# Two-layer transformer on one core: the first and last passes as written-out lists, new orders inside the loops, two additions moved to GpSimd

## The chip, the cores and the metric

One Trainium2 chip, one core. The metric is the device time of one execution in microseconds (us). Three runs of the kernel before gave 437.34, 437.37 and 436.63, median 437.34. Five engines work side by side, each on its own list of instructions: TensorE (PE, with its weight loads shown apart as PEld), VectorE (DVE), ScalarE (ACT), GpSimd (POOL) and SyncE (SP), which here only issues DMAs. They wait for each other by semaphores.

## The reference, cut to what matters

The input is x of 8 images, 256 tokens and 128 features, in float32. First comes a dilated attention without weights (every second token of each segment of 128, 16 heads of 8), added to x, then a layer norm. Then come two layers of a second transformer, each over the same 8 images (as 2 sequences of 1024 tokens in the original code, here taken as it is given, 8 by 256):

```
h = shift_token(x);  q, k, v = split(h @ wqkv)             # 8 heads of 64
q, k = rotary(l2norm(q) * qs, l2norm(k) * ks)
x = x + local_attention(q, k, v) @ wo                      # windows of 64, masked
h = layernorm(shift_token(x)) * lg + lb
a, g = split(h @ w1 + b1);  x = x + (a * gelu(g)) @ w2 + b2
...
out = layernorm(x_in + x)                                   # the last layer norm
```

## The kernel before, in words

**Items.** A work item n is one image in one layer, so there are 16 (STEPS = 16, image n mod 8). An item's two tiles of 128 tokens are called t = 0 and 1. Ahead of the items stands the dilated attention of all eight images (the functions whose names begin with a_). Its layer norm is placed into X by SP in two groups, images 0 to 2 and 3 to 7 (place_stream, line 365); items 0 to 2 need the first group, item 3 and later ones the second.

**Passes.** The items run as a software pipeline. Pass u works at the same time on item u (projection, rotation, norms of q and k), item p = u - 1 (scores, softmax), item o = u - 2 (second half of the attention, its output projection, the layer norm) and item f = u - 3 (feed-forward). Every engine has a function body(u, norm) that lists the steps of a pass in that engine's order; it is written once with `if exists(...)` around the steps, so the first and last passes are the same order with holes in it. walk (line 306) calls it: directly up to pass 2, as a hardware loop for passes 3 to 10 (eight times) and 11 to 14 (four times; norm is true there, for the last layer norm of image b = u - 11), and directly for 15 to 18. Two engines step off the pattern for pass 17 (ending, line 302).

**What waits for what.** A step starts when its engine has come to it in its list and its semaphores have arrived, so a late step holds everything behind it in the same list. The PSUM banks are few: bank_q, bank_k and bank_v hold the projections and then the feed-forward of an older item, bank_s the scores, bank_t0 and bank_t1 the transposes, bank_o the attention output, both output projections and, once, the shifted biases.

**The steps named below, by line.** PE: transpose_h 688, project 702 (three matmuls of 512 columns), transpose_q 722, transpose_k 737, scores 748 to 768, transpose_p 789, attend 806 and 809, transpose_o 821, project_o 830, transpose_h2 839, ffn_up 857, ffn_down 870, shift_of_biases 672 (24 narrow matmuls). DVE: rotate 1257 and 1260, sum_squares 1274 and 1279, row_min 1286, copy_qT 1291, copy_kT 1297, copy_paT 1303, invert_sums 1309, normalize_o 1319, add_attention 1331, rest_of_hT 1340, statistics 1346 to 1351, normalize_h2 1359, rest_of_h2T 1367, gate 1388, add_ffn 1395, norm_statistics 1405 to 1417, norm_output 1424; in the beginning a_softmax 1151 and 1155, a_shares 1176 to 1191, a_statistics 1201 to 1210, a_normalize 1216 (one instruction for each image and half: six for the first group, ten for the second). ACT: squares_of 1007, exps 1015, copy_qT 1022, copy_oT 1031, copy_v 1038, gelu_of 1046, copy_pT 1056, load_table 1063, round_h2T 1069, round_hT 1076; scaling and rounding of w1 1135 and 1139, round_wqkv 977. POOL: a_spread 467, rotary_tables 480, rest_of_wqkv 484, a_power 502, add_rotated 511, inverse_norms 519, normalize 527, reciprocal_deviation 534 and 536, deviation_of_output 540, add_bias 549, the rest of w1 585.

**The SP queue.** In its order: the loads, place_stream(0), then for each n the copies of V, the shift of the attention output by one token (416 to 419, the DMA that statistics waits for), the next V, and in the late passes the output. place_stream(1) stands behind body(2), and so behind `sp.wait_ge(s_o_ps[0], 1)`, the first attend(0, 0). transpose_h(3) waits for it. The SP list is not touched by the change.

**The beginning.** On PE the dilated attention runs to its end, then three waits for constants, then pass -1, 0, the shift of the biases, 1 and 2. On DVE a_shares(1) stands ahead of pass 0, a_statistics(1) ahead of pass 1 and a_normalize(1) ahead of pass 2. On POOL the rest of w1 and of the second layer's wqkv stands between passes 1 and 2.

## Time and profile before

| what | us |
|---|---|
| median of three runs | 437.34 |
| the profiled execution | 436.35 |
| its span, first to last instruction | 434.5 |
| dilated attention, to its last DVE instruction | 0 to 42.6 |
| passes -1 to 2 | 42.6 to 112.36 |
| passes 3 to 10, eight times | 112.36 to 277.68 |
| passes 11 to 14, four times | 277.68 to 365.62 |
| passes 15 to 18 | 365.62 to 434.5 |

The start of a pass is read here at the first transpose of transpose_o (line 821) on PE. The span leaves out 1.85 us of the profiled execution's time, ahead of the first instruction and behind the last. Busy time of an engine in a stretch says how full it is, and the waits between engines say who held whom.

### The profile page before, as it was taken

The page shows a single profiled execution, that of the slowest core. Times are in us where ns is not written, and L with a number is a line of the kernel's source. Part 1 is how long each engine was busy: PE and PEld are TensorE (multiplying, and loading weights), DVE is VectorE, ACT ScalarE, POOL GpSimd, SP SyncE. Part 2 cuts the span into 40 slices and gives each one's busy share as a digit, 9 for nine tenths or more (in the row PEclk, how much of TensorE's full clock was granted, in tenths as well). Part 3 has the DMA queues.
Part 4 walks back from the last instruction along what each step waited for, and adds up shares of the span by engine and source line. Part 5 has one row for each costly group of instructions (what it writes and reads, how often), then busy time and mean ns, then how long its engine had stood idle before and what let it go on. Part 6 is the DMA issues. An engine that isn't in the chain of part 4 may idle for free.

```text
span 434.5 us, 13221 instructions
## 1 busy us (share of the span) xinstructions
PE 380.1 (87%) x4450; PEld 318.6 (73%) x4450; DVE 356.6 (82%) x788; ACT 298.6 (69%) x909; POOL 299.9 (69%) x257
## 2 busy tenths in 40 slices
PE   8859579957899999999999999998989898989844
PEld 6646457636788888888797979797878787878733
DVE  2888647899798989898989898989898989895653
ACT  1755236815788888888888888878777787877611
POOL 5751195797869797887878787968686868784220
PEclk9986855986999999999999999999999999999978
DMA  5622020004121101112121112210202020202000
GB/s 173 223 54 40 2 72 2 25 2 111 45 56 37 54 36 54 61 34 78 33 60 42 48 42 90 73 50 32 72 30 72 30 72 30 63 32 64 20 6 25
DMA packets 25537, 23.29 MB, mean 54 GB/s; under 512 B 9595, under 2 KB 18469, under 8 KB 25509
## 3 DMA queue, kind: packets, MB, share of 16 engines
q1 hardware_dynamic: 25509, 22.93, 17.6%
q8 instruction: 16, 0.26, 0.3%
q14 instruction: 12, 0.10, 0.1%
HBM read 4.92 MB, written 1.05 MB: 14 GB/s over the span
## 4 chain that ended last, share of the span: by engine, by line
PE 46%; DVE 14%; issue 10%; POOL 7%; DMA 2%; SPq 2%; ACT 1%; DVEq 0%; POOLq 0%; ACTq 0%
PE banks L702 9%; PE banks L857 7%; PE banks L806 5%; PE banks L830 5%; PE banks L789 4%; PE banks L870 3%; PE banks L722 3%; PE banks L821 3%; DVE ss L1274 2%; DVE a_xn L1216 2%; PE banks L765 2%; POOL rnorm L519 2%; PE banks L737 2%; DVE rot_s L1260 2%; DVE o_sb L1319 2%
## 5 line engine op out<-in xcount | busy, mean ns | idle before, releaser
L519 POOL TENSOR_TENSOR rnorm<-ssf,minus_half 128x16 f32<-128x16 f32 x32 | 93.4, 2920 | 27.4 <-DVE ssf L1279 27.4
L1015 ACT ACTIVATE probs<-banks,smin 128x128 f32<-128x128 f32 x256 | 90.3, 373 | 9.2 <-DVE smin L1286 9.1
L511 POOL TENSOR_TENSOR qrot<-rot_c,rot_s 128x512 f32<-128x512 f32 x32 | 40.8, 1276 | 48.1 <-DVE rot_s L1260 48.1
L1015 ACT ACTIVATION_READ_ACCUMULATOR probs<-banks,smin 128x1 f32 x256 | 55.0, 215 | 0.0
L1007 ACT ACTIVATE squares<-banks 128x512 f32<-128x512 f32 x64 | 38.5, 601 | 18.8 <-DVE rot_s L1260 17.5
L702 PE MATMUL banks<-wqkv_hi,hT_hi 128*128 128x512 f32 (+1 forms) x96 | 44.6, 465 | 7.2 <-ACT V_next L1038 2.7
L1056 ACT ACTIVATE probsT<-banks 128x512 f32<-128x512 f32 x48 | 28.9, 602 | 28.9 <-PE banks L789 28.9
L1257 DVE TENSOR_TENSOR rot_c<-banks,rot_tab 128x512 f32<-128x512 f32 x64 | 43.9, 685 | 4.2 <-PE banks L702 4.2
L1260 DVE TENSOR_TENSOR rot_s<-banks,rot_tab 128x512 f32<-128x512 f32 x64 | 43.6, 681 | 0.0
L806 PEld LDWEIGHTS banks<-V,probsT 128*64 128x64 f32 x512 | 32.8, 137 | 12.4 <-issue 5.9
L511 POOL TENSOR_TENSOR krot<-rot_c,rot_s 128x512 f32<-128x512 f32 x32 | 41.3, 1290 | 0.0
L1046 ACT ACTIVATE wqkv_sb<-banks,b_sb 114x256 f32<-114x256 f32 (+1 forms) x48 | 22.6, 474 | 26.9 <-PE banks L857 25.6
L806 PE MATMUL banks<-V,probsT 128*64 128x64 f32 x512 | 38.1, 226 | 3.4 <-ACT probsT L1056 3.3
L1388 DVE SCALAR_TENSOR_TENSOR wqkv_sb<-banks,b_sb,wqkv_sb 114x256 f32<-114x256 f32 (+1 forms) x48 | 21.8, 479 | 23.0 <-ACT wqkv_sb L1046 23.0
L1274 DVE TENSOR_REDUCE ss<-squares 128x16 f32<-128x1024 f32 x32 | 38.7, 1210 | 2.1 <-issue 1.2
L789 PE MATMUL banks<-ident,probs 128*128 128x128 f32 x256 | 40.2, 280 | 0.0
L702 PE MATMUL banks<-wqkv_hi,hT_lo 128*128 128x512 f32 (+1 forms) x96 | 40.2, 418 | 0.0
L702 PE MATMUL banks<-wqkv_lo,hT_hi 128*128 128x512 f32 (+1 forms) x96 | 40.0, 416 | 0.0
L1286 DVE TENSOR_REDUCE smin<-banks 128x8 f32<-128x1024 f32 x32 | 38.3, 1196 | 0.1
L1063 ACT ACT_TABLE_LOAD x29 | 37.2, 1283 | 0.5
L830 PEld LDWEIGHTS banks<-wo_sb,oT 128*128 128x128 f32 x256 | 32.2, 192 | 6.3 <-issue 2.5
L830 PE MATMUL banks<-wo_sb,oT 128*128 128x128 f32 (+1 forms) x256 | 35.4, 281 | 1.5 <-DVE X L1395 0.6
(130 smaller groups left out, 1127.1 us busy)
## 6 DMA issues: line engine op xcount, KB each, us to landing
V<-V_next SPq DMA_DIRECT2D x32, 256.0 KB, 2.3
Vmix<-V_next SPq DMA_DIRECT2D x16, 128.0 KB, 2.4
Vmix<-V SPq DMA_DIRECT2D x16, 128.0 KB, 2.4
wqkv_sb<-in_L_ffn_wqkv_dram SPq DMA_DIRECT2D x2, 768.0 KB, 9.3
xs<-X SPq DMA_DIRECT2D x12, 128.0 KB, 2.0
out_dram<-wqkv_sb SPq DMA_DIRECT2D x8, 128.0 KB, 1.9
x_parts<-x_parts SPq DMA_DIRECT2D x16, 56.0 KB, 2.1
X<-in_L_ffn_w_dram SPq DMA_DIRECT2D x2, 341.0 KB, 7.4
```

The lines of the kernel that those rows point to most:

```text
L511: nc.gpsimd.tensor_tensor((qrot, krot)[which][t][:, :], rot_c[t][:, which, :], rot_s[t][:, which, :], ALU.add).then_inc((s_qrot, s_krot)[w ...
L519: nc.gpsimd.tensor_tensor(rnorm[t][:, :], ssf[t][:, :], minus_half[:, :], ALU.pow).then_inc(s_rnorm[t], 1)
L702: last = nc.tensor.matmul(bank[:, :], h[:, P * t:P * t + P], w[:, bass.ds(layer(n), 1), which, :].rearrange("p o n -> p (o n)"), start=(i ...
L789: last = nc.tensor.transpose(bank[:, P * j:P * j + P], probs[t][:, 4 * half + j, :], ident[:, :])
L806: nc.tensor.matmul(bank_o[64:P, cols], probsT[:, SLOT[h], 64:P], (V1 if t else V0)[:, cols], start=True, stop=True)
L830: last = nc.tensor.matmul(bank_o[:, 0:DIM], oT[:, j, :], wo_sb[:, bass.ds(layer(n), 1), j, :].rearrange("p o n -> p (o n)"), start=(j == 0 ...
L1007: nc.scalar.activation(squares[:, which, :], (bank_q, bank_k)[which][:, :], ACT.Square, scale=QK_SCALE ** -0.5).then_inc(done[t], 1)
L1015: last = nc.scalar.activation(probs[t][:, h, :], bank_s[:, half, P * (h % 4):P * (h % 4) + P], ACT.Exp, bias=smin[t][:, h:h + 1], scale=-1 ...
L1257: nc.vector.tensor_tensor(heads(rot_c[t][:, which, :]), heads(bank[:, :]), table[:, :, 2 * which, :].broadcast_to([P, HEADS, DH]), ALU.mult)
L1260: nc.vector.tensor_tensor(heads(rot_s[t][:, which, :]).rearrange(half, s=2), heads(bank[:, :]).rearrange(half, s=2)[:, :, ::-1, :], table[ ...
L1274: nc.vector.tensor_reduce(ss[:, :, 0:1], squares[:, :, :].rearrange("p w (h d) -> p (w h) d", d=DH), AX.X, ALU.add).then_inc(s_ss[t], 1)
L1286: nc.vector.tensor_reduce(smin[t][:, :], bank_s[:, :, :].rearrange("p a (h j) -> p (a h) j", j=P), AX.X, ALU.min).then_inc(s_smin[t], 1)
```

## The change

The list below is the diff, cut. The orders of the passes that the text speaks of stand in it; the semaphores are the same but for added waits where a step may now come before what it once stood behind.

```diff
-        def walk(eng, body, first=-1):
-            for u in range(first, FULL):
-                body(u, False)
+        def walk(eng, body, late):
             with eng.Fori(FULL, LAST_NORM) as u:
-                body(u, False)
+                body(u)
             with eng.Fori(LAST_NORM, STEPS - 1) as u:
-                body(u, True)
-            for u in range(STEPS - 1, STEPS + 3):
-                body(u, True)
+                late(u)
...
@@ gpsimd @@
+            def sum_with_input(b):
+                pool.wait_ge(x_ready, BATCH + STEPS - BATCH + b + 1)
+                if exists(b - 1):
+                    pool.wait_ge(s_fout, b)
+                nc.gpsimd.tensor_tensor(f_y[:, :, :], X[:, bass.ds(b, 1), :, :].rearrange(whole),
+                                        X[:, bass.ds(b + STEPS, 1), :, :].rearrange(whole), ALU.add).then_inc(s_fy, 1)
             def deviation_of_output(b):
+                pool.wait_ge(s_fmv, b + 1)
+                if exists(b - 1):
+                    pool.wait_ge(s_frstd, b)
+                nc.gpsimd.tensor_tensor(f_ve[:, :], f_mv[:, :, 1], eps[:, :], ALU.add).then_inc(s_fve, 1)
                 pool.wait_ge(s_fve, b + 1)
...
+            a_spread(0)
+            a_spread(1)
+            rotary_tables(0)
+            a_spread(2)
...
+            normalize(1, 0, 1)
+            rest_of_w1(0)
+            rest_of_w1(1)
+            add_rotated(1, 1, 0)
+            add_rotated(1, 1, 1)
+            rest_of_wqkv(1, 0)
+            inverse_norms(1, 1)
+            add_rotated(2, 0, 0)
+            normalize(1, 1, 0)
+            normalize(1, 1, 1)
+            add_rotated(2, 0, 1)
+            inverse_norms(2, 0)
+            rest_of_wqkv(1, 1)
+            normalize(2, 0, 0)
+            rest_of_wqkv(1, 2)
+            normalize(2, 0, 1)
+            add_rotated(2, 1, 0)
+            add_bias(0)
+            reciprocal_deviation(0)
+            inverse_norms(2, 1)
+            normalize(2, 1, 0)
+            add_rotated(2, 1, 1)
+            normalize(2, 1, 1)
+            walk(pool, body, late)
...
@@ tensor, passes 3 to 10 @@
+            def body(u):
+                transpose_q(p, 0)
+                transpose_k(p, 0)
+                transpose_o(o, 0)
+                transpose_p(o, 1, 0)
+                transpose_p(o, 1, 1)
+                project_o(o, 0)
+                scores(p, 0)
+                transpose_h2(f)
+                attend(o, 1)
+                ffn_up(f, 0)
+                ffn_up(f, 1)
+                ffn_up(f, 2)
+                transpose_q(p, 1)
+                project(u, 0, 0)
+                project(u, 0, 1)
+                project(u, 0, 2)
+                transpose_k(p, 1)
+                transpose_o(o, 1)
+                ffn_down(f)
...
@@ tensor, beginning @@
+            a_values(6)
+            transpose_h(0)
+            project(0, 0, 0)
...
+            transpose_h(1)
+            a_values(7)
+            project(1, 0, 0)
+            project(1, 0, 1)
+            project(1, 0, 2)
+            transpose_k(0, 0)
+            transpose_q(0, 0)
             shift_of_biases()
...
+            project(2, 0, 1)
+            attend(0, 0)
+            project(2, 0, 0)
...
@@ scalar, beginning @@
+            squares_of(1, 0, 0)
+            scale_w1(0)
+            scale_w1(1)
+            round_w1(0)
+            round_w1(1)
+            round_wqkv(1, 0)
+            copy_v(1, 1)
+            squares_of(1, 0, 1)
...
@@ scalar, end @@
+            load_table(ACT.Exp, 27)
+            copy_qT(15)
+            exps(15, 0, 0)
+            copy_oT(14, 1)
+            exps(15, 0, 1)
+            copy_pT(15, 0, 0)
+            copy_pT(15, 0, 1)
+            exps(15, 1, 0)
+            copy_oT(15, 0)
+            exps(15, 1, 1)
...
@@ vector @@
             def norm_statistics(b):
-                nc.vector.tensor_tensor(f_y[:, :, :], X[:, bass.ds(b, 1), :, :].rearrange(whole),
-                                        X[:, bass.ds(b + STEPS, 1), :, :].rearrange(whole), ALU.add).then_inc(s_fy, 1)
                 dve.wait_ge(s_fy, b + 1)
...
-                nc.vector.memset(f_ve[:, :], EPS)
+                nc.vector.memset(ve_wait[:, :], 0.0)
...
-                dve.wait_ge(s_fmv, b + 1)
-                nc.vector.tensor_scalar(f_ve[:, :], f_mv[:, :, 1], EPS, None, ALU.add).then_inc(s_fve, 1)
...
+            def late(u):
+                invert_sums(o, 1)
+                rest_of_h2T(f)
+                row_min(p, 0)
+                gate(f, (0,))
+                gate(f, (1,))
+                gate(f, (2,))
...
+            sum_squares(0, 1)
             a_shares(1)
+            rotate(1, 0, 0)
...
+            a_statistics(1)
+            sum_squares(1, 0)
+            row_min(0, 0)
+            a_normalize(1)
+            copy_kT(0, 1)
+            rotate(1, 1, 0)
...
+            add_ffn(14)
+            statistics(15)
+            norm_statistics(6)
+            normalize_h2(15)
+            rest_of_h2T(15)
+            norm_output(6)
+            gate(15, (0,))
```

## Rows read from the trace of the kernel before

**Rows 1.** The head of the page.

```profile
span 434.5 us, 13221 instructions
```

**Rows 2.** Busy by stretch: its length; PE, PEld, DVE, ACT, POOL; PE clock, DMA.

```profile
0.00:42.60 42.60, 33.63 (x451) 25.54 (x452) 31.63 (x63) 21.80 (x41) 20.97 (x35) 0.88 0.43 125
42.60:82.90 40.30, 31.05 (x235) 23.42 (x235) 27.10 (x68) 19.10 (x48) 23.69 (x16) 0.70 0.07 21
82.90:112.36 29.46, 19.63 (x219) 15.45 (x217) 26.99 (x43) 14.54 (x54) 23.67 (x19) 0.83 0.24 60
```

**Rows 3.** The same view for the eight passes and for the four late ones.

```profile
112.36:277.68 165.32, 160.80 (x1969) 139.02 (x1969) 145.57 (x305) 136.51 (x430) 132.06 (x104) 1.00 0.16 51
277.68:365.62 87.94, 82.12 (x985) 69.98 (x985) 79.56 (x187) 68.03 (x217) 69.14 (x57) 1.00 0.16 50
```

**Rows 4.** Waits: one row of passes 3 to 10, one of 11 to 14.

```profile
PE banks L821 <- DVE o_sb L1319: 5.3, 9, 1.4
...
DVE wqkv_sb L1388 <- ACT wqkv_sb L1046: 5.3, 4, 1.3
```

**Rows 5.** The chain that ended last, 83 to 112 us: start, length, step.

```profile
83.03 0.70 DVE o_sb L1319
...
89.63 9.08 DVE a_xn L1216 x8
...
98.72 0.65 SPq L371
...
112.36 0.66 PE banks L821 x4
```

**Rows 6.** Groups of instructions of the whole span: busy us, mean ns; idle before.

```profile
L519 POOL TENSOR_TENSOR rnorm<-ssf,minus_half 128x16 f32<-128x16 f32 x32 | 93.4, 2920 | 27.4 <-DVE ssf L1279 27.4
L1015 ACT ACTIVATE probs<-banks,smin 128x128 f32<-128x128 f32 x256 | 90.3, 373 | 9.2 <-DVE smin L1286 9.1
...
L511 POOL TENSOR_TENSOR krot<-rot_c,rot_s 128x512 f32<-128x512 f32 x32 | 41.3, 1290 | 0.0
...
L1286 DVE TENSOR_REDUCE smin<-banks 128x8 f32<-128x1024 f32 x32 | 38.3, 1196 | 0.1
...
L527 POOL TENSOR_TENSOR krot<-krot,rnorm 128x512 f32<-128x512 f32 x32 | 33.4, 1044 | 2.3
...
L549 POOL TENSOR_TENSOR mask<-x_parts,b_sb 128x256 f32<-128x256 f32 x16 | 11.6, 724 | 0.0
...
L484 POOL TENSOR_TENSOR wqkv_lo<-wqkv_sb,wqkv_hi 128x512 fp32r<-128x512 f32 x6 | 7.5, 1265 | 0.0
```

**Rows 7.** Timeline: POOL's last norm of item 2; a_normalize alone, beside POOL; POOL then.

```profile
120.47 1.04 POOL L527 TENSOR_TENSOR krot<-krot,rnorm 128x512 f32<-128x512 f32 x1
...
36.83 0.34 DVE L1216 TENSOR_SCALAR a_xn<-a_y,a_mv,a_rstd 128x128 f32<-128x128 f32 x1
...
93.01 1.66 DVE L1216 TENSOR_SCALAR a_xn<-a_y,a_mv,a_rstd 128x128 f32<-128x128 f32 x1
...
92.97 1.62 POOL L585 TENSOR_TENSOR w_lo<-X,w_hi 128x682 fp32r<-128x682 f32 x1
```

**Rows 8.** Groups: the addition and the epsilon on DVE; timeline: norm_output beside line 549.

```profile
L1405 DVE TENSOR_TENSOR wqkv_sb<-X 128x256 f32 (+1 forms) x8 | 3.4, 422 | 0.1
...
L1417 DVE TENSOR_SCALAR f_ve<-f_mv 128x2 f32<-128x2 f32 x8 | 1.4, 170 | 0.3
...
421.89 0.99 DVE L1424 TENSOR_SCALAR wqkv_sb<-wqkv_sb,f_mv,f_rstd 128x128 f32<-128x128 f32 x2 [0.81 <-POOL f_rstd L540]
```

**Rows 9.** Timeline of the end: start, length, engine, step, idle before.

```profile
374.88 0.48 PE L702 MATMUL banks<-wqkv_hi,hT_hi 128*128 128x512 f32 x1
...
393.03 1.05 POOL L527 TENSOR_TENSOR qrot<-qrot,rnorm 128x512 f32<-128x512 f32 x1
...
414.23 0.29 DVE L1331 TENSOR_TENSOR x_parts<-banks,X 128x128 f32<-128x128 f32 x1 [0.37 <-PE banks L830]
...
423.27 0.56 PE L857 MATMUL banks<-h2T_lo,w_hi 128*114 128x256 f32 x1 [1.53 <-DVE h2T_lo L1367]
```

924 lines of the change are left out of this document (614 added, 310 removed).

## The prediction, written before the changed kernel had run

> **What bounds the kernel now.** I read the page first for the span of 434.5 us [rows 1], then busy time by stretch, then the waits, then the chain. The kernel is four kernels in a row, with different limits.
>
> In passes 3 to 10, 165.32 / 8 = 20.67 us each, PE is busy for 160.80 / 8 = 20.1 us [rows 3]. The reader is to see that little can be won here: 0.57 us a pass at most. The one wait of PE that shows is for normalize_o, ahead of transpose_o: 5.3 us in eight passes, 0.66 each [rows 4].
>
> In passes 11 to 14, 87.94 / 4 = 21.98 us each, DVE is busy for 79.56 / 4 = 19.9 us and PE for 82.12 / 4 = 20.5 us [rows 3]. A pass is 1.31 us longer than one without the last layer norm. DVE's one large wait is for the first gelu, 5.3 / 4 = 1.3 us a pass [rows 4]. So DVE's own list sets these passes, and the wait stands in it because nothing else was put there.
>
> Before pass 3 no engine is full. Of the first 42.6 us PE is busy for 33.6 and DVE for 31.6; of the next 40.3 PE for 31.1, DVE for 27.1, POOL for 23.7, with the granted clock at 0.70 on average, between the levels of 1.2 and 2.4 GHz [rows 2]. The last stretch is 29.46 us with PE busy for 19.6, DVE 27.0 and POOL 23.7 [rows 2]. There the chain says who holds whom: after attend(0, 0) (its normalize_o starts at 83.03) come 9.08 us of a_normalize(1), then at 98.72 the issue of the second placement, the placement itself, SP's steps for item 0, and at 112.36 pass 3 [rows 5].
>
> The end is one item's latency. From the first projection of item 15 at 374.88 to its last add_attention at 414.23 it is 39.35 us, and 20 us more to the end of the span [rows 9].
>
> **The change part by part.**
>
> *The last 30 us before pass 3.* a_normalize(1), ten instructions, moves from ahead of pass 2 to after row_min(0, 0), before attend(0, 0). So SP finds its input ready when attend(0, 0) has freed it, and places the second group some 15 us earlier than now; this placement is then off the chain. What is late next is POOL, whose list must still run: three inverse_norms at 2.92, three rest_of_wqkv at 1.27, four add_rotated at 1.29, six normalize at 1.04, add_bias and reciprocal_deviation (0.72 each by the row of add_bias) [rows 6]. That is 8.8 + 3.8 + 5.2 + 6.2 + 1.4 = 25.4 us. Pass 3 may start before this list ends: now POOL ends its last normalize of item 2 at 121.51 [rows 7], 9.15 us after 112.36. So 25.4 - 9.15 = 16.3 us after attend(0, 0) against 29.5 now, a gain of 13.2 if POOL never waits. It will wait: rest_of_wqkv and the rest of w1, which now stand together, are spread between norms, and DVE must bring each sum of squares. The lower bound is what a_normalize(1) alone gives back: 9.08 us for ten instructions of which one alone takes 0.34 [rows 7], so 9.08 - 3.4 = 5.7. I take 10, nearer to the POOL sum, since every other engine has less to do in that time.
>
> *The first 83 us.* rotary_tables(0) moves up on POOL to before a_spread(2) and waits for its tables; a_shares(1) moves behind the first item's rotations, so the 4 us that it holds them now go away; project(1, ...) goes ahead of the biases' shift. Against that, on ACT squares_of(1, 0, 1) now stands behind the scaling and rounding of w1, which wait for shift_of_biases on PE; sum_squares(1, 0) stands behind that on DVE, and in front of row_min(0, 0), a_normalize(1) and everything of item 0. Following the lists with the durations of now, attend(0, 0) comes within 1 us of where it is. I take 0, between 2 us lost and 3 gained.
>
> *Passes 3 to 10.* Transposes of q and k now come ahead of transpose_o, 0.9 us of work that covers the 0.66 us wait. But both transpose_p(o, 1, ...) go ahead of project_o and scores; the second needs all eight exponentials of that tile, about 3 us of ACT (8 x 0.373 [rows 6]) that start when copy_v is done, so some 0.4 us of PE's time is lost there. Net 0.25 a pass, 2.0 in eight. Bounds: 0.57 x 8 = 4.6 won (PE full), or 0.5 x 8 = 4 lost.
>
> *Passes 11 to 14.* Off DVE go the addition, 0.422, and the epsilon, 0.170 [rows 8]: 0.59 us. row_min(p, 0) moves ahead of the gates, 1.2 us of work [rows 6] into the 1.3 us wait for the gelu [rows 4]. Together 1.8 us, which would bring DVE to 20.2 and leave PE's 20.5 as the floor. POOL gets 0.72 (the row of add_bias, same shape [rows 6]) and 0.2 us more beside 69.14 / 4 = 17.3 busy [rows 3], which fits. I take 20.8 us a pass, 1.2 less: 4.8 in four. Bounds: 21.98 - 20.5 = 1.48, so 5.9, and 0.59 a pass less a DVE instruction held up by POOL's new one. What that costs is seen where norm_output ran beside add_bias: 0.99 us for the two instructions [rows 8], where one alone takes 0.34 (the same operation and shape in [rows 7]), so 0.3 to 0.4 us. That leaves 0.2 a pass, 0.8 in four.
>
> *The end.* Item 15's q norm comes at 394.08 [rows 9], 19.2 us after its first projection, and POOL sets that; it stays. Then, by the new lists: transpose and copy of q 1.1, exponentials of tile 0 with a copy between 3.5, scores 1.3, row_min 1.2, exponentials of tile 1 with a copy between 3.5, transpose_p 0.5, copy 0.6, second half of attend 0.5, normalize_o 0.7, transpose_o and copy 1.3, project_o and add_attention 1.5. That is 15.7, to 34.9 instead of 39.35: 4.4 less. What goes is row_min(15, 0) behind gates and row_min(15, 1) behind the last-norm steps. In the tail rest_of_h2T(15) moves ahead of norm_output(6): PE waited 1.53 us for it [rows 9]. The last image pays for the move to GpSimd, with no cover left: 0.72 instead of 0.42, and a second handoff, 0.4 in all. Net 4.4 + 1.5 - 0.4 = 5.5; bounds 2 and 8.
>
> **Sum.** 10 + 0 + 2.0 + 4.8 + 5.5 = 22.3 us off the profiled execution's 436.35, which gives 414.0; that execution lies 1.0 under the median, so 415.0 for a median.
>
> **The port that DVE and GpSimd share.** a_normalize takes 0.34 us alone and 1.66 beside a rest_of_w1 of 1.62: each starts with a GpSimd instruction and ends with it [rows 7]. So the ten instructions cost 9.08 us because POOL had its long additions and subtractions at that time. The Trainium skill (SBUF — State Buffer, "SBUF: two separate sides") says that the two engines share one pair of ports, held for a whole instruction by whichever starts first, and that a DVE instruction in a 2-port mode, or with two SBUF inputs, needs it. By that rule the trace's pairs are the general case, and every step moved to GpSimd is a new instruction that can hold DVE.
>
> **The rivals.**
>
> A: the pair meets again. In the new list a_normalize(1) runs just when POOL comes out of inverse_norms(1, 0) with its normalize and w1 steps. If each of the ten again waits for one of them, the 5.7 us are not won but moved ahead of attend(0, 0). For: POOL's list is dense there. Against: a pow of 2.92 us lies in that place too. 415.0 + 5.7 = 420.7, with the late passes at their lower bound 424.7. Chance 0.2. This is what the skill's rule speaks for.
>
> B: the loops do not move, since their orders exchange one wait for another: 415.0 + 2.0 + 4.8 = 421.8. Chance 0.15.
>
> C: POOL's sum holds and PE's floor is reached: 3 more at the start, 2.6 more in the eight passes, 1 more in the late ones, 1 at the end: 407.4. Chance 0.12.
>
> D, slower: transpose_p(o, 1, 1) holds PE. It stands ahead of project_o, scores and attend in each of twelve passes. If it waits for ACT by more than 22.3 / 12 = 1.9 us a pass, all is given back; that needs the exponentials of tile 1 to start 1.5 us later than now. At 2.5 us, of which 0.4 is in the sum already, it is 415.0 + 12 x 2.1 = 440.2. Against: ACT is busy for 136.51 / 165.32 = 83% only [rows 3]. Chance 0.04.
>
> E: the orders do little anywhere, because the waits between lists, not their order, set the time: within 1 us of now, 437. Chance 0.03.
>
> My forecast has 0.46. **Numbers.** 415.0 us; 405 to 427 holds the forecast with its bounds, A, B and C. Two runs of this kernel differ by up to 0.2%, which is what can be told from no change. Faster by more than 0.2%: 0.93 (the forecast, A, B, C); within: 0.03 (E); slower: 0.04 (D).
>
> **What would show it.** Right: a_normalize(1) ends before attend(0, 0), the second placement follows it at once, and pass 3 starts near 102; passes of 20.4 and 20.8; the last add_attention some 35 us after item 15's first projection. Wrong: a_xn above 1 us each (A); PE waiting for probs at line 789 (D); pass 3 after 107 (start mis-sized); a late pass above 21.5, with POOL's new addition ahead of a waiting normalize.

## The result, and the profile after

The changed kernel takes 415.89 us (median of four runs, 415.47 to 417.82), the kernel before 437.36 in the same session (436.63 to 437.86): a ratio of 0.951, 95% interval 0.948 to 0.955. The profiled run is the slowest of the four, with a span of 415.9 us; the spans of the other three are some 2 us shorter. A second profile of the same kernel has a span of 411.9 us and is called the reference run below. Two of the six runs of x_end_old, 430.63 and 430.66 us, count as slow and stand in no time given for it here.

The head of the page, to be held against [rows 1], and its first part, busy time by engine:

```profile
span 415.9 us, 13243 instructions
## 1 busy us (share of the span) xinstructions
PE 377.8 (91%) x4450; PEld 317.2 (76%) x4450; DVE 345.6 (83%) x772; ACT 298.5 (72%) x909; POOL 307.1 (74%) x273
```

Where the time went is best read from one mark for each item, the transpose_h on PE that starts it (line 749 of the changed kernel, 688 before). The timeline of PE, start and length, the marks of items 3 and 4:

```profile
99.25 0.44 PE L749 MATMUL banks<-ident,X 128*128 128x128 f32 x2
...
119.34 0.44 PE L749 MATMUL banks<-ident,xs 128*128 128x128 f32 x2
```

The same marks in all the profiles, in us. "Pass 3" runs from the mark of item 3 to that of item 4 and so on; "end" is from the mark of item 15 to the end of the span.

| kernel | item 3 at | pass 3 | passes 4-10, each | pass 11 | passes 12-14, each | end | span |
|---|---|---|---|---|---|---|---|
| before | 110.48 | 21.61 | 20.67 | 21.61 | 22.11 | 69.81 | 434.5 |
| after | 99.25 | 20.09 | 20.77 | 21.04 | 20.65 | 68.15 | 415.9 |
| after, reference run | 97.31 | 20.10 | 20.76 | 21.01 | 20.69 | 66.07 | 411.9 |
| x_start_only | 97.0 | 23.38 | 20.67 | 21.61 | 22.10 | 70.87 | 423.8 |
| x_body_old | 97.1 | 25.64 | 20.67 | 21.75 | 20.69 | 69.03 | 420.3 |
| x_late_old | 97.2 | 20.10 | 20.75 | 26.62 | 26.24 | 70.15 | 438.0 |
| x_add_dve | 97.1 | 20.11 | 20.76 | 21.02 | 21.29 | 66.81 | 414.3 |
| x_end_old | 95.0 | 20.10 | 20.76 | 21.01 | 20.69 | 78.07 | 421.5 |
| x_end_old_sum | 97.5 | 20.09 | 20.76 | 21.02 | 20.66 | 71.00 | 416.9 |
| x_norm_early | 109.0 | 26.17 | 20.67 | 21.63 | 22.10 | 71.24 | 439.0 |
| x_norm_late | 103.5 | 20.08 | 20.77 | 21.00 | 20.65 | 68.22 | 420.2 |
| x_end_scores | 98.2 | 20.10 | 20.75 | 21.03 | 20.70 | 68.24 | 414.9 |
| x_end_late_ffn | 97.3 | 20.09 | 20.77 | 21.03 | 20.67 | 78.84 | 424.7 |
| x_end_free | 99.5 | 20.10 | 20.75 | 21.04 | 20.69 | 69.37 | 417.4 |

From before to the reference run the start gives 13.2 us, pass 3 1.5, passes 4 to 10 cost 0.7, passes 11 to 14 give 4.9 and the end 3.7: 22.6, which is 434.5 - 411.9. In the profiled run of the result it is 11.2, 1.5, -0.7, 4.9 and 1.7. With the same lists and TensorE's granted clock at 1.00 the passes repeat to 0.05 us from kernel to kernel. The clock is at 1.00 in nearly every pass of the table; it is 0.87 in pass 3 of x_body_old and of x_norm_early and about 0.9 in passes 12 to 14 of x_late_old. The start and the end don't repeat, and the two runs of one kernel differ there by 2 us each.

Busy time of the changed kernel by stretch, as in [rows 2, 3] (length; PE, PEld, DVE, ACT, POOL; granted clock, DMA):

```profile
42.60:70.88 28.28, 22.87 (x185) 17.91 (x184) 23.12 (x56) 14.27 (x27) 18.74 (x13) 0.80 0.09 29
70.88:99.25 28.37, 22.05 (x299) 17.43 (x298) 25.02 (x52) 19.55 (x73) 28.29 (x20) 1.00 0.23 55
...
99.25:264.75 165.50, 163.72 (x1972) 139.78 (x1968) 145.95 (x303) 136.58 (x431) 131.29 (x104) 1.00 0.17 52
264.75:347.75 83.00, 81.58 (x988) 68.94 (x984) 78.74 (x180) 68.24 (x219) 72.22 (x63) 1.00 0.17 53
```

In the last 28 us before pass 3 GpSimd is busy for 28.29 us of 28.37, and the chain of a_normalize and a placement [rows 5] is gone. That GpSimd's list now sets this stretch is not shown: TensorE waits for it 0.43 and 0.34 us there, and in the reference run not at all between attend(0, 0) and the mark of item 3, where TensorE itself is busy for 14.94 of 16.35 us:

```profile
80.96:97.31 16.35, 14.94 (x201) 12.14 (x201) 13.87 (x24) 11.31 (x40) 16.01 (x12) 1.00 0.39 95
```

The granted clock counts too: it is 1.00 in this stretch and was 0.83 in the last 29.46 us before [rows 2]. How much of the gain is the clock no run separates. In passes 3 to 10 PE is busy for 163.72 of 165.50 us, 99%.

The waits of passes 3 to 10 (total us, times, longest): the one for normalize_o ahead of transpose_o [rows 4] is no longer in the list, and the wait for probs ahead of transpose_p, rival D's, is 1.6 us in eight passes.

```profile
DVE wqkv_sb L1693 <- ACT wqkv_sb L1240: 6.0, 16, 0.6
...
PEld banks L854 <- ACT probs L1209: 1.6, 8, 0.2
```

And of passes 11 to 14, where [rows 4] had 5.3 us for the gelu:

```profile
DVE wqkv_sb L1693 <- ACT wqkv_sb L1240: 2.2, 8, 0.4
```

a_normalize(1) in the changed kernel: timelines of DVE (first and last of ten) and of SyncE's queue, where the second placement now goes out at once behind attend(0, 0):

```profile
72.44 0.34 DVE L1535 TENSOR_SCALAR a_xn<-a_y,a_mv,a_rstd 128x128 f32<-128x128 f32 x1
...
74.75 0.35 DVE L1535 TENSOR_SCALAR a_xn<-a_x,a_mv,a_rstd 128x128 f32<-128x128 f32 x1
...
82.32 2.75 SPq L363 DMA_DIRECT2D X<-a_xn  x4
```

The ten take 0.34 us each where they took up to 1.66 [rows 7], beside an inverse_norms(1, 0) of 2.90 us that starts at 72.06.

The end of the changed kernel in its profiled run, PE's first projection of item 15 and DVE's steps of items 13 to 15, to be held against [rows 9]:

```profile
357.00 0.50 PE L765 MATMUL banks<-wqkv_hi,hT_hi 128*128 128x512 f32 x1
...
381.26 0.42 DVE L1700 TENSOR_TENSOR X<-banks,mask 128x256 f32<-128x256 f32 x1 [1.08 <-PE banks L937]
...
383.23 0.29 DVE L1636 TENSOR_TENSOR x_parts<-banks,X 128x128 f32<-128x128 f32 x1
...
388.28 1.00 DVE L1664 TENSOR_SCALAR h2n<-x_parts,mv,rstd 128x128 f32<-128x128 f32 x2 [0.60 <-POOL rstd L521]
389.75 0.29 DVE L1636 TENSOR_TENSOR x_parts<-banks,X 128x128 f32<-128x128 f32 x1 [0.46 <-PE banks L897]
...
396.33 0.29 DVE L1636 TENSOR_TENSOR x_parts<-banks,X 128x128 f32<-128x128 f32 x1 [2.59 <-PE banks L897]
```

From the first projection to the last add_attention it is 39.33 us, in the reference run 38.11, before 39.35. The prediction had 34.9. That is the question that the experiments on the end are about.

The 1.2 us between the two runs of the changed kernel all lie behind add_attention(14, 1), and there TensorE's clock differs. Here is that stretch in the result's run and in the reference run (the clock is the number behind the brackets, 0.87 and 1.00):

```profile
383.23:396.33 13.10, 11.46 (x151) 9.98 (x149) 6.45 (x20) 7.67 (x25) 2.50 (x5) 0.87 0.06 16
```

```profile
381.33:393.15 11.82, 9.92 (x151) 8.54 (x149) 6.34 (x19) 7.68 (x25) 2.51 (x5) 1.00 0.07 18
```

The kernel before had a clock of 1.00 up to its last add_attention, so its 39.35 us are to be held against the 38.11 of the reference run.

### The profile page after: what moved, and what is told of

It reads as the page before. It is cut to its first block, busy times and chain, and to the rows that moved or that the text cites. A ratio compares the mean times of both kernels' runs of the same rounds, so it can differ in the third digit from the quotient of the medians.

```text
span 415.9 us, 13243 instructions
## 1 busy us (share of the span) xinstructions
PE 377.8 (91%) x4450; PEld 317.2 (76%) x4450; DVE 345.6 (83%) x772; ACT 298.5 (72%) x909; POOL 307.1 (74%) x273
## 4 chain that ended last, share of the span: by engine, by line
PE 54%; issue 13%; DVE 12%; POOL 10%; ACT 4%; DMA 4%; SPq 1%; DVEq 0%; POOLq 0%; ACTq 0%
PE banks L765 9%; PE banks L924 7%; PE banks L854 5%; PE banks L897 5%; PE banks L871 4%; PE banks L937 3%; DMA x_parts<-x_parts 3%; PE banks L830 2%; PE banks L785 2%; POOL rnorm L504 2%; PE banks L800 2%; PE banks L833 2%; PE banks L886 2%; PE banks L701 2%; DVE ss L1579 2%
## 5 line engine op out<-in xcount | busy, mean ns | idle before, releaser
L1209 ACT ACTIVATION_READ_ACCUMULATOR probs<-banks,smin 128x1 f32 x256 | 60.4, 236 | 0.0
L765 PE MATMUL banks<-wqkv_hi,hT_hi 128*128 128x512 f32 (+1 forms) x96 | 43.3, 451 | 2.6 <-DVE hT_lo L1645 1.8
L1201 ACT ACTIVATE squares<-banks 128x512 f32<-128x512 f32 x64 | 37.1, 608 | 11.7 <-DVE rot_s L1565 11.6
L854 PE MATMUL banks<-ident,probs 128*128 128x128 f32 x256 | 39.2, 283 | 5.8 <-ACT probs L1209 3.5
L854 PEld LDWEIGHTS banks<-ident,probs 128*128 128x128 f32 x256 | 28.8, 144 | 13.5 <-issue 7.6
L765 PE MATMUL banks<-wqkv_hi,hT_lo 128*128 128x512 f32 (+1 forms) x96 | 39.1, 407 | 0.0
L765 PE MATMUL banks<-wqkv_lo,hT_hi 128*128 128x512 f32 (+1 forms) x96 | 38.8, 404 | 0.0
L897 PE MATMUL banks<-wo_sb,oT 128*128 128x128 f32 (+1 forms) x256 | 36.2, 285 | 1.1 <-ACT oT L1225 0.9
L897 PEld LDWEIGHTS banks<-wo_sb,oT 128*128 128x128 f32 x256 | 32.1, 193 | 5.8 <-issue 2.5
```

The lines of the kernel that those rows point to most:

```text
L765: last = nc.tensor.matmul(bank[:, :], h[:, P * t:P * t + P], w[:, bass.ds(layer(n), 1), which, :].rearrange("p o n -> p (o n)"), start=(i ...
L854: last = nc.tensor.transpose(bank[:, P * j:P * j + P], probs[t][:, 4 * half + j, :], ident[:, :])
L897: last = nc.tensor.matmul(bank_o[:, 0:DIM], oT[:, j, :], wo_sb[:, bass.ds(layer(n), 1), j, :].rearrange("p o n -> p (o n)"), start=(j == 0 ...
L1209: last = nc.scalar.activation(probs[t][:, h, :], bank_s[:, half, P * (h % 4):P * (h % 4) + P], ACT.Exp, bias=smin[t][:, h:h + 1], scale=-1 ...
```

## The experiments

All were timed in five rounds beside the kernel before. Its median was 436.8 to 437.4 us throughout, its single runs 435.37 to 439.36 us, so 0.9% apart and not the 0.2% of the three runs that the prediction went by.

### a_ref: the changed kernel again

No edit.

> The changed kernel itself, again, as the reference for the others. Ratio to the kernel before 0.949 to 0.955, about 416 us. In its profile: transpose_h(3) near 99.2 us, passes 4 to 10 at 20.8 us each, passes 11 to 14 at 20.7 us, add_attention(15, 1) 39.3 us after the first projection of item 15. If the profiled run of before with its 417.8 us was an unusual one, one of these stretches comes out 1 to 2 us shorter here; theory: the last one, since the first three are long runs of equal passes.

415.50 us (413.81 to 416.36), ratio 0.951 [0.948, 0.954]. The start is 1.9 us shorter than in the result's profiled run and the end 2.1, the passes are equal; I had thought of the end alone. (The run with 417.8 us that the expectation speaks of is the changed kernel's.) The medians of the other kernels are compared with this 415.5; the intervals are some 1 us to either side.

### x_start_only: the new start alone

```
-            def body(u): ... late(u): ... and the end's list, on every engine   (new orders)
+            the same three with the old orders; sum and epsilon of the last norm on DVE
-            copy_paT(1)
-            normalize_h2(0)
+            normalize_h2(0)
+            copy_paT(1)
```

> The new start alone: the sequences of passes 3 to 14 and of the end, and the additions for the last layer norm on DVE, are the old ones (normalize_h2(0) goes one place up in the start, since the old loop wants it so). Theory from the two traces: the start gives 11.2 us up to transpose_h(3) and 1.5 us in the first pass of the loop, so 437.4 - 12.7 = 424.7 us. Rival, the sum of the prediction: start 10.0 us and nothing in the first pass, so 427.3 us. Passes 4 to 10 take 20.67 us each as before, passes 11 to 14 21.98 us.

425.84 us (425.30 to 428.65), ratio 0.976 [0.973, 0.979]: 11.0 us gained, between the two. The start itself gives 13.5 us here, but pass 3 takes 23.38 us where it took 21.61, so 1.8 us are given back at the seam. The new start leaves item 2 ready early; the old pass begins with transpose_o, which waits for DVE, and only then transposes q and k.

### x_body_old: the old order in passes 3 to 10

```
             def body(u):
-                transpose_q(p, 0)
-                transpose_k(p, 0)
                 transpose_o(o, 0)
+                transpose_q(p, 0)
+                transpose_k(p, 0)
...
```

(every engine's list of these passes is the old one)

> The changed kernel with the old order in passes 3 to 10 alone (normalize_h2(0) one place up in the start, as the old loop wants). Theory from the traces: the new order costs 0.1 us a pass against 20.67, so the old one gives 8 x 0.1 = 0.8 us back: 415.1 us, passes at 20.67 us. Rival, the prediction: the new order gives 0.25 us a pass, so 417.9 us. If the 1.5 us of the first pass belong to the order and not to the seam, 416.5 us.

419.80 us (418.32 to 422.04), ratio 0.960 [0.957, 0.963], 4.3 us slower than with the new order, and so not what either number said. Passes 4 to 10 are 20.67 us, as the first theory had it: in the steady state the new order costs 0.1 us a pass. But pass 3 takes 25.64 us and not 20.1. This profile is of the slowest run. The start and pass 3 have the same lists here as in x_start_only, where pass 3 took 23.38 us. Pass 3 there and here:

```profile
96.97:120.35 23.38, 20.57 (x250) 17.44 (x247) 17.63 (x41) 16.80 (x54) 16.73 (x14) 1.00 0.15 44
```

```profile
97.11:122.75 25.64, 23.30 (x250) 20.42 (x247) 17.71 (x41) 16.83 (x54) 15.59 (x13) 0.87 0.13 40
```

So the old order costs 3.3 us in pass 3 at full clock, and the other 2.3 us come with TensorE's clock, which averages 0.87 of full speed here. The timeline of DVE and of GpSimd at that seam:

```profile
99.99 0.69 DVE L1596 COPY qT<-banks 128x512 f32<-128x512 f32 x1 [2.02 <-PE banks L785]
...
102.29 0.20 POOL L519 TENSOR_TENSOR ve<-mv,eps 128x2 f32<-128x2 f32 x1 [4.12 <-DVE mv L1656]
```

copy_qT(2) waits 2.02 us for the transposes behind transpose_o, statistics(0) stands behind copy_qT on DVE, and GpSimd's reciprocal_deviation waits 4.12 us for it, with inverse_norms(2, 1) behind. (At full clock, in x_start_only, the same two waits are 1.19 and 1.90 us.) The new order of the passes earns its time once, in the pass that takes over from the start.

### x_late_old: the old order in passes 11 to 14, the sum still on GpSimd

```
             def late(u):                # GpSimd
                 add_rotated(u, 0, 1)
                 inverse_norms(u, 0)
                 normalize(u, 0, 0)
                 sum_with_input(b)
             def late(u):                # DVE, old order
                 add_attention(o, 1)
+                norm_statistics(b)
                 rotate(u, 1, 1)
...
```

> The changed kernel with the old order in passes 11 to 14 alone; the sum of input and output and epsilon stay on GpSimd (the sum between its two normalizations of half 0). DVE works without a gap in the new passes of 20.68 us, and idles about 1.3 us in each old pass of 22.1. Theory, order and move share it: the move takes two DVE instructions of some 0.42 and 0.17 us off each pass and the order closes the gaps, so with the old order the passes take 21.5 us, and the kernel 415.5 + 3.3 = 418.8 us. Rival, the move alone: passes stay at 20.7 us, 415.5 us. Third, a sum that GpSimd gives late holds DVE at norm_statistics as in the old end (3.4 us of waiting there): passes above 23 us, over 425 us.

440.29 us (439.20 to 441.69), ratio 1.0075 [1.0056, 1.0094]: slower than the kernel before, the third case. Passes 12 to 14 take 26.24 us. The timelines of one of them, GpSimd and then DVE:

```profile
306.47 2.91 POOL L504 TENSOR_TENSOR rnorm<-ssf,minus_half 128x16 f32<-128x16 f32 x1 [0.98 <-DVE ssf L1584]
...
310.46 0.73 POOL L529 TENSOR_TENSOR wqkv_sb<-X 128x256 f32 x1
```

```profile
311.22 0.48 DVE L1708 BATCH_NORM_STATS2 f_st<-wqkv_sb 128x6 f32<-128x128 f32 x2 [3.17 <-POOL wqkv_sb L529]
```

DVE, at norm_statistics, stands 3.17 us for a sum that GpSimd computes in 0.73, because the sum is behind the pow of 2.91; and rotate(u, 1, 1), on which the next half of q and k hangs, is behind norm_statistics on DVE. TensorE's clock is not what makes these passes long: pass 11, all at 1.00, takes 26.62 us. The move to GpSimd is worth 0.6 us a pass or costs 4, by where the sum stands on GpSimd and where DVE asks for it. The changed kernel puts norm_statistics behind sum_squares(u, 1), and there no wait for the sum shows.

### x_add_dve: new orders, the sum and epsilon back on DVE

```
             def norm_statistics(b):
+                nc.vector.tensor_tensor(f_y[:, :, :], X[...b...], X[...b + STEPS...], ALU.add).then_inc(s_fy, 1)
                 dve.wait_ge(s_fy, b + 1)
...
+                nc.vector.tensor_scalar(f_ve[:, :], f_mv[:, :, 1], EPS, None, ALU.add).then_inc(s_fve, 1)
```

> The changed kernel with the sum of input and output and epsilon's addition back on DVE, all orders new. Theory: DVE, which has no gap in passes 11 to 14, gets its two instructions back (about 0.5 us a pass as starts stand apart), so the passes take 21.2 us, 4 x 0.5 = 2.0 us, and the end 1 us more for its four images: 415.5 + 3.0 = 418.5 us. Rival: the order alone gave the gain and DVE's share was hidden: 415.5 us.

418.47 us (416.12 to 420.22), ratio 0.958 [0.956, 0.961], 3.0 us above the changed kernel, as the theory said. Passes 12 to 14 take 21.29 us against 20.69. So of the 1.42 us that a late pass gained (22.11 to 20.69), 0.60 is the move and 0.82 the order.

### x_end_old and x_end_old_sum: the old end on the changed kernel

The first:

```
             inverse_norms(15, 0)        # GpSimd; every engine's end list is the old one
             normalize(15, 0, 0)
+            sum_with_input(4)
             normalize(15, 0, 1)
```

> The changed kernel with the old order of the end (steps 15 to 18, the additions still on GpSimd). Theory from the traces: the new end gives only 1.7 us, so 415.9 + 1.7 = 417.6 us. Rival, the prediction's term: the new end gives 5.5 us, so 421.4 us. A third: the old end gains from GpSimd's additions what the new one does, and the order alone is worth nothing or costs (415 us).

426.5 us (median of four, 423.47 to 427.77), 2.4% under the kernel before: none of the three. The end takes 78.07 us. DVE's timeline shows the same wait as above, for image 4's sum, ahead of rotate(15, 1, 1):

```profile
364.65 0.48 DVE L1708 BATCH_NORM_STATS2 f_st<-wqkv_sb 128x6 f32<-128x128 f32 x2 [3.38 <-POOL wqkv_sb L529]
```

The second moves that one instruction:

```
             add_rotated(15, 0, 1)
+            sum_with_input(4)
             inverse_norms(15, 0)
             normalize(15, 0, 0)
-            sum_with_input(4)
             normalize(15, 0, 1)
```

> As the old end on the changed kernel, but with GpSimd's sum for image 4 ahead of inverse_norms(15, 0) and not behind it. There DVE stood 3.38 us at norm_statistics(4), ahead of rotate(15, 1, 1), for a sum that GpSimd gave at 363.9 behind a pow of 2.9 us. Theory: that one place of the sum made the end 78 us; now it takes 70 to 71 us as in the kernel with the new start alone, in all 415.5 + 4.8 = 420 us. Rival: the seam from the new passes to the old end costs it: the end stays above 75 us, 425 us or more.

419.84 us (418.83 to 420.80), ratio 0.961 [0.960, 0.963]. The end is 71.00 us: 7.1 us in the profiles, 6.6 in the medians, for one place of a 0.73 us instruction. And the new end is worth 419.8 - 415.5 = 4.3 us against the old one with the sum well placed.

### x_norm_early: the kernel before, with a_normalize(1) ahead of body(1)

```
             a_statistics(1)
+            a_normalize(1)
             body(1, False)
-            a_normalize(1)
```

> The kernel before, with a_normalize(1) moved on DVE from behind body(1) to ahead of it (beside an idle GpSimd; it waits for a_power(1), whose pow ends at 74.8). Theory: its ten instructions take 0.34 us each and not 1.1 to 1.7, DVE is free 11 us sooner after attend(0, 0), the second placement goes out early, but work of body(1) starts 4.7 us later and GpSimd's own dense stretch of 85 to 99.8 us stays, so transpose_h(3) comes at 106 to 109 and not at 110.5: 437 - 2 to - 4 = 433 to 435 us. Rival 1, all of the start's gain is this one meeting: 426 us. Rival 2, the delay of body(1) costs as much as the meeting did: 437 us or more.

439.51 us (438.15 to 440.78), ratio 1.005 [1.003, 1.006], 2.5 us slower: rival 2. The meeting is gone (ten instructions of 0.34 us from 76.05 on), and item 3 comes 1.5 us sooner, but pass 3 takes 26.17 us. GpSimd's timeline:

```profile
100.35 1.65 POOL L585 TENSOR_TENSOR w_lo<-X,w_hi 128x682 fp32r<-128x682 f32 x1
...
103.59 3.74 POOL L484 TENSOR_TENSOR wqkv_lo<-wqkv_sb,wqkv_hi 128x512 fp32r<-128x512 f32 x3
```

Seven microseconds of weights in one piece stand ahead of item 2's rotations, and DVE's normalize_h2 waits 4.9 us for what is behind them (the waits of 108 to 136 us). These weights begin 7.4 us later than before (92.97 [rows 7]), and the edit itself is a reason for that: it puts a_normalize(1) ahead of all of pass 1 on DVE, where the change puts it behind row_min(0, 0). DVE stands for the pow there, and normalize_o of attend(0, 0) comes at 90.52 us, where it was at 83.03 [rows 5]:

```profile
76.05 0.35 DVE L1216 TENSOR_SCALAR a_xn<-a_y,a_mv,a_rstd 128x128 f32<-128x128 f32 x1 [2.08 <-POOL a_rstd L502]
...
90.52 0.69 DVE L1319 TENSOR_TENSOR o_sb<-banks,rsums 128x512 f32<-128x512 f32 x1 [1.18 <-PE banks L809]
```

In pass 3 TensorE's clock is 0.87 besides. So a_normalize moved alone to this place gains nothing. That it needs GpSimd's list taken apart as well fits the rows, but a_normalize alone in its new place was not run.

### x_norm_late: the changed kernel, with a_normalize(1) behind invert_sums(0, 0)

```
             row_min(0, 0)
-            a_normalize(1)
...
             invert_sums(0, 0)
+            a_normalize(1)
```

> The changed kernel with a_normalize(1) on DVE moved back from ahead of copy_kT(0, 1) to behind invert_sums(0, 0), near 82 us, where GpSimd works without a gap on normalizations, rests of w1 and additions. Theory: DVE's ten scalings meet GpSimd's two-input operations again and take 1.0 to 1.7 us each, 10 us in all and not 2.6, ahead of copy_kT(1, 0) and normalize_o(0, 0), and the second placement goes out 10 us later: transpose_h(3) at 105 to 108 us and not 97.3, 415.5 + 8 to + 11 = 424 to 427 us. Rival: GpSimd's work of this stretch doesn't slow them (0.34 us each as beside its pow), only 2.6 us lie in DVE's way: 416 to 418 us.

419.00 us (418.11 to 422.09), ratio 0.957 [0.954, 0.960]: 3.5 us lost and not 8 to 11. The theory fell. (The profile is of the slowest run, with item 3 at 103.5 us, 6.2 later than in the reference run. TensorE's clock is 0.84 between attend(0, 0) and that mark, and 1.00 in the reference run.) DVE's and then GpSimd's timeline:

```profile
81.81 0.76 DVE L1535 TENSOR_SCALAR a_xn<-a_y,a_mv,a_rstd 128x128 f32<-128x128 f32 x1
82.49 0.34 DVE L1535 TENSOR_SCALAR a_xn<-a_x,a_mv,a_rstd 128x128 f32<-128x128 f32 x1
...
84.54 0.34 DVE L1535 TENSOR_SCALAR a_xn<-a_x,a_mv,a_rstd 128x128 f32<-128x128 f32 x1
```

```profile
81.17 1.31 POOL L479 TENSOR_TENSOR wqkv_lo<-wqkv_sb,wqkv_hi 128x512 fp32r<-128x512 f32 x1
82.41 2.94 POOL L504 TENSOR_TENSOR rnorm<-ssf,minus_half 128x16 f32<-128x16 f32 x1
```

The first of the ten meets a subtraction and ends just behind it, at 82.57 against 82.48. The other nine run beside the pow at 0.34 us each, as if GpSimd were idle. That is the case in the changed kernel too (72.44 to 75.1 beside a pow). The start pays 2.6 us of DVE's time in a worse place and a later second placement.

### x_end_scores: scores(15, 1) two places up

```
             transpose_p(15, 0, 0)
+            scores(15, 1)
             project_o(14, 1)
             transpose_p(15, 0, 1)
-            scores(15, 1)
```

> The changed kernel with scores(15, 1) on TensorE two places up in the end, ahead of project_o(14, 1) and transpose_p(15, 0, 1). Theory: row_min(15, 1) and exps(15, 1) hang on scores(15, 1), which stood behind project_o(14, 1), which stands until add_ffn(13); now exps(15, 1) begin 1.2 to 1.6 us sooner, attend(15, 0) 1.0 us later, and add_attention(15, 1) comes 0.5 to 1.5 us sooner: 414 to 415 us. Rival: the attend(15, 0) chain sets the end and pays the 1.0 us: 416.5 us.

416.60 us (415.46 to 418.71), ratio 0.952 [0.949, 0.955], 1.1 us above the changed kernel. That is the rival's number, but the intervals of the two overlap, so the rows have to say it. scores(15, 1) start 34.43 us after the mark of item 15, in the reference run 35.51. Yet row_min(15, 1) came no sooner (37.14 against 36.96), since on DVE it stands behind add_attention(14, 1):

```profile
383.59 0.29 DVE L1636 TENSOR_TENSOR x_parts<-banks,X 128x128 f32<-128x128 f32 x1 [1.36 <-PE banks L897]
383.80 1.21 DVE L1591 TENSOR_REDUCE smin<-banks 128x8 f32<-128x1024 f32 x1
```

And add_attention(14, 1), behind project_o(14, 1), came 1.43 us later (36.93 against 35.50), and so did add_attention(15, 0) (43.10 against 41.76) and add_attention(15, 1) (48.67 against 47.32), by 1.34 and 1.35, though normalize_o(15, 0) came only 0.7 us later. This was the first sign of what holds the end.

### x_end_late_ffn and x_end_free: image 13's FFN behind the last attention

```
 ScalarE:
-            load_table(ACT.Gelu, 26), gelu_of(13, ...), load_table(ACT.Exp, 27)
             exps(15, 0, 0)
...
             exps(15, 1, 1)
+            load_table(ACT.Gelu, 26), gelu_of(13, ...)
 TensorE:
-            ffn_down(13)
...
             project_o(15, 1)
+            ffn_down(13)
 GpSimd: add_bias(13) behind normalize(15, 1, 1); x1b has a second buffer for item 14
```

> The changed kernel with another end: exps(15, 0) ahead of the gelu of image 13, whose gates, ffn_down(13) and add_ffn(13) come behind the last attention, so that two of ScalarE's table loads go (1.28 us and its use of 0.20 each) and scores(15, 1) no longer stand behind project_o(14, 1), which stood for add_ffn(13); x1b has a second buffer for item 14, and add_bias(13) goes behind the last normalization of k. Theory, the prediction's mis-sized term: ScalarE's load, gelu, load ahead of exps(15, 0), 4.5 us, were what kept the end at 38 to 39 us from the first projection of item 15 to add_attention(15, 1); without them 33 to 35 us, so 4 us less: 411 to 412 us. Rival 1: the ffn of image 13, now ahead of that of 14 and 15 in the tail, gives it back behind add_attention(15, 1): 415 us. Rival 2: add_attention(15, 0) and attend(15, 1) stand for normalize_h2(14), which hangs on the shift by DMA: gain 2 us, 413.5 us.

424.80 us (423.34 to 428.45), ratio 0.971 [0.967, 0.975]: 9.3 us slower than the changed kernel, worse than either rival. DVE's and SyncE's timelines show two queues that I had not followed through:

```profile
377.09 0.29 DVE L1638 TENSOR_TENSOR x_parts<-banks,X 128x128 f32<-128x128 f32 x1 [3.56 <-POOL mask L549]
```

```profile
404.60 0.40 SPq L426 DMA_DIRECT2D out_dram<-wqkv_sb  x1
405.11 0.61 SPq L410 DMA_DIRECT2D x_parts<-x_parts  x1
```

The shift of item 15 could have gone out after 398.8, and stood until 405.1 behind the output of image 5, whose norm the edit had made late. The second form takes both waits out (cut; it also moves project_o(14, 0), attend(14, 1) and row_min(15, 1) forward, and like the first it has project_o(15, 0) behind transpose_p(15, 1, ...)):

```
+            add_bias(13)                # GpSimd, ahead of inverse_norms(15, 1)
 SyncE:
-            for n in range(STEPS, STEPS + 4): body(n, True)
+            body(STEPS, True); body(STEPS + 1, False); body(STEPS + 2, False); outputs of images 5, 6, 7
```

> The end with the ffn of image 13 behind the last attention once more, with the two waits taken out that its first form ran into: DVE stood 3.56 us at add_attention(14, 0) for add_bias(13), which I had put behind the normalizations of k (now it is ahead of inverse_norms(15, 1)), and the shift of item 15 stood on SyncE from 398.8 to 405.1 us behind the output of image 5, whose norm_output(5) now comes late (now SyncE issues the outputs of images 5 to 7 behind that shift). project_o(14, 0) and attend(14, 1) also go ahead of parts of ffn_up(13). Theory: the two waits were 2.3 to 3.5 and 5.8 us of the 9 us lost, and without them the table loads saved show: add_attention(15, 1) at 44 to 46 us from transpose_h(15), where the changed kernel has 47.3, and 411 to 413 us in all. Rival: a tail in which images 13, 14 and 15 come one behind the other at 60% of TensorE's clock gives it back, add_attention(15, 1) as said but 415.5 us or more in all.

417.99 us (417.08 to 419.32), ratio 0.955 [0.954, 0.957]. 6.8 us come back, but it is 2.5 us slower than the changed kernel, and the theory falls: row_min(15, 1) comes 2.5 us sooner (34.45 after the mark against 36.96), and add_attention(15, 1) 1.6 us later (48.92 against 47.32). Here are DVE's steps of items 14 and 15, first in the reference run of the changed kernel, then in this one:

```profile
379.36 0.42 DVE L1700 TENSOR_TENSOR X<-banks,mask 128x256 f32<-128x256 f32 x1 [1.09 <-PE banks L937]
...
381.33 0.29 DVE L1636 TENSOR_TENSOR x_parts<-banks,X 128x128 f32<-128x128 f32 x1
...
386.39 1.00 DVE L1664 TENSOR_SCALAR h2n<-x_parts,mv,rstd 128x128 f32<-128x128 f32 x2 [0.61 <-POOL rstd L521]
387.59 0.29 DVE L1636 TENSOR_TENSOR x_parts<-banks,X 128x128 f32<-128x128 f32 x1 [0.20 <-DVE h2n L1664]
...
393.15 0.29 DVE L1636 TENSOR_TENSOR x_parts<-banks,X 128x128 f32<-128x128 f32 x1 [2.59 <-PE banks L897]
```

```profile
383.92 0.29 DVE L1643 TENSOR_TENSOR x_parts<-banks,X 128x128 f32<-128x128 f32 x1 [0.21 <-PE banks L904]
...
389.38 0.57 DVE L1671 TENSOR_SCALAR h2n<-x_parts,mv,rstd 128x128 f32<-128x128 f32 x2
390.87 0.29 DVE L1643 TENSOR_TENSOR x_parts<-banks,X 128x128 f32<-128x128 f32 x1 [0.92 <-PE banks L904]
...
396.95 0.29 DVE L1643 TENSOR_TENSOR x_parts<-banks,X 128x128 f32<-128x128 f32 x1 [2.19 <-PE banks L904]
```

The row to see is `[0.20 <-DVE h2n L1664]`: add_attention(15, 0) waits for normalize_h2(14), because both use the one x1_parts. From add_attention(14, 1) it takes the shift by DMA, statistics, GpSimd's deviation and the normalization to free it: 387.59 - 381.33 = 6.26 us. But project_o(15, 0), which add_attention(15, 0) needs too, ends less than 0.4 us before it, and in the result's run it came last (`[0.46 <-PE banks L897]`). In x_end_free the same way takes 6.95 us, and the last wait is for project_o(15, 0), 0.92 us, since it stands there behind transpose_p(15, 1, ...). From add_attention(15, 0) it is 5.56 and 6.08 us to the last one.

Nor does this run show that item 15's exponentials lie beside the chain. ScalarE's last exponential of half 1 ended 41.62 us after the mark in the reference run and 41.21 here. Of the 2.5 us that row_min gained, 0.4 arrived: between the two exps(15, 1) stands copy_oT(15, 0), which waited 0.88 us for TensorE, and ahead of them two copies that came late:

```profile
387.24 0.60 ACT L1234 ACTIVATE oT<-banks 128x512 f32<-128x512 f32 x1 [0.88 <-PE banks L893]
```

## Why the prediction was right, and where it was off

The predicted 415.0 us against 415.9, inside the range, with the sign right. The mechanism of each stretch, point by point:

*The last 30 us before pass 3*, 10 us, bounds 5.7 and 13.2. Right in kind: the second placement follows attend(0, 0) at once (82.32) and is off the chain. That GpSimd's list is late next was half right: it is full, but TensorE hardly waits for it. Item 3 comes 11.2 us sooner in the result's profile and 13.2 in the reference run, at the upper bound rather than at 10, and some of it may be the higher clock (1.00 against 0.83), which was not in the sum. My lower bound had a misreading in it: the 9.08 us of [rows 5] are of eight instructions, as the row says. The ten run from 87.99 to 98.69 us, 10.7 us, and alone they take 2.65, so the bound should have been 8. And it was not confirmed: x_norm_early, with a_normalize moved alone, though to another place, is 2.5 us slower.

*The first 83 us*, 0. attend(0, 0) ended at 82.9 us before, at 81.7 in the result's profile and at 81.0 in the reference run. Right.

*Passes 3 to 10*, 2.0 us won. The net was 0.8, but nothing of it in the way I said. The wait for normalize_o did go, and transpose_p's wait for the exponentials is 0.2 us a pass and not 0.4. Yet passes 4 to 10 became 0.1 us longer, with PE's view now full: the 1970 matmuls of these passes count as busy for 163.72 us, where they counted 160.80 [rows 3]. I read the 0.57 us between a pass and PE's busy time as room. It was not: the busy time of the same instructions grew into it. Why the modelled ends spread so is left open. The 1.5 us come from pass 3 alone, and there the order matters much more than I had thought (3.3 us at full clock in x_start_only, 5.5 with the lower clock of x_body_old): it is the seam between the start's list and the loop.

*Passes 11 to 14*, 4.8 us: 4.9 measured. Here both parts are confirmed: 0.60 us a pass for the move (0.59 in the sum) and 0.82 for the order. The sum took 1.2 for both, since PE's 20.5 was to be the floor; it was 1.42 in passes 12 to 14 and 0.6 in pass 11. A third condition was only in the list of signs, as a late pass with the new addition ahead of a waiting normalize: the sum must be computed before DVE asks for it. With the sum behind the pow and norm_statistics ahead of rotate(u, 1, 1), the same move makes the pass 26.2 us.

*The end*, 5.5 us. This is the term that was mis-sized: 4.4 of it was that the last add_attention comes 34.9 us after the first projection of item 15. It came after 39.33 in the result's profile and after 38.11 in the reference run. With the clock at 1.00, as before, that step gave 1.2 us, and at 0.87 it gave nothing. The reference run, held against the prediction's own list in us from the first projection, says where the other 3.2 went:

| | predicted | measured |
|---|---|---|
| q norm done | 19.2 | 19.4 |
| q copied | 20.3 | 21.8 |
| exponentials of tile 0 done | 23.8 | 25.1 |
| row_min(15, 1) done | 26.3 | 29.0 |
| exponentials of tile 1 done | 29.8 | 32.4 |
| last add_attention | 34.9 | 38.1 |

Two things were missing. The load of the exponential table (1.28 us and its use of 0.20) was not in the sum; it is the first 1.5 us. And I had item 15's steps follow each other at once, where they stand in one list with item 14's. In TensorE's list scores(15, 1), in DVE's row_min(15, 1), stand behind item 14's project_o(14, 1) and add_attention(14, 1), and these stand for add_ffn(13): that is 1.4 us more. The last 0.6 us lie behind the exponentials, most of them in attend(15, 1). Its first half starts 42.80 us after the mark of item 15, when copy_paT(15), which stands behind add_attention(15, 0) on DVE, is done (42.66), and so it is still in the way when ScalarE's copy for the second half is done (42.97).

From add_attention(14, 1) two ways lead to the last one. One runs over its shift and layer norm to add_attention(15, 0), the other over row_min(15, 1) and the exponentials; in the reference run they meet at attend(15, 1) within some tenths of a us. add_attention(14, 1) itself comes 26.3 us after the first projection (381.33 - 355.04), before it was 26.0; that part did not move at all. That the end hangs on it is shown by x_end_scores: 1.43 us put in there come out as 1.35 at the last add_attention. Which of the two ways is the longer is not shown. x_end_free shortened neither by more than 0.4 us.

The rest of the end's gain, to 3.7 us in the profiles and 4.3 in the medians, is the earlier first projection (0.98 us sooner after the mark of item 15) and the tail behind the last add_attention. The tail depends on the clock. It is 21.1 and 21.2 us in x_start_only and x_end_old_sum, which have the old list and a clock of 0.69 and 0.67 there. It is 19.6 in the result's profile, with the new list and 0.73. So the tail gives some 1.5 us, where the prediction had 1.1 (1.5 for rest_of_h2T(15) less 0.4 for the move to GpSimd): about right.

*The rivals.* A, the pair meets again in a_normalize(1): no, 0.34 us each. B, the loops do not move: half of it, for passes 4 to 10. C needed PE's room in the passes, which isn't there; of C, the start's 3 us more came in the reference run. D, transpose_p holds PE by more than 1.9 us a pass: no, 0.2 us. What the rivals lacked is the case that x_late_old shows, which ends at 440: the moved sum itself as the wait.

So the total came out partly by luck, through errors of both signs: 1 to 3 us more at the start, about 1 less in passes 3 to 10, 1 to 4 less at the end.

A version that beats the changed kernel by more than the runs scatter was not found. The seven passes that take 20.67 us in the old order and 20.76 in the new would give 0.6 us with the new order in pass 3 alone, and a second x1_parts would free add_attention(15, 0) from normalize_h2(14). By the rows of the reference run that alone is worth some tenths of a us, since project_o(15, 0) is done just before. Neither was tried.

## What to carry to other kernels

When work moves to an engine in order, two places decide it, not one: where the giver computes it and where the taker asks; a 0.73 us sum cost 4 us a pass behind a 2.9 us pow. For the latency of the last item, don't add up its own steps alone: look at what each of them stands behind in its engine's list and which single buffer it shares with the item before it. Here that was about half of what the sum lacked, and a table load the rest. An order must be judged at its seams too: one that is worth nothing in the steady passes gave 3.3 us in the pass that took over from the start. And before two profiles are compared in a stretch, compare TensorE's granted clock there: 2.3 us of difference in one pass came with it, between two kernels with the same lists in it.
